# A conditioned attention and Mamba block: the condition's products moved into the first batch's Q, K and V, and the clip of dt moved to ScalarE

## The edit

1. Start: x of batch 0 is GpSimd's first transfer, wq and wk are loaded ahead of the condition's weights, and the first batch's norm, Q, K and V begin without the condition. The condition's 80 products stand after front step 24 and its 16 transposes after step 30. The five 512-column chunks of the condition go to column groups 0, 32, 64, 96 and 0 of TensorE's array (output partitions) instead of all to group 0. The buffers of the weights, rows and biases move so that they do not overlap the front's. Zeroing area_acc waits for the products.
2. Each batch: TensorE transposes x_dbl for C after all transposes of U rather than after the second, into banks 4 and 5. project_dt(1) stands after tile 4 rather than tile 2. VectorE no longer clips: ScalarE computes r = Relu(16 - b - p), then Exp(16 - r) in place of Exp(min(p + b, 30)).

```diff
-            sp.wait_ge(s_erb.sem, 1)
-            sp.dma_start(gate_rows, erow[:, 4 * D:5 * D]).then_inc(s_gate.sem, 16)
-            sp.wait_ge(s_gate.sem, 16)
-            sp.wait_ge(s_pro.sem, PRO)
...
+            sp.dma_start(wq, q_w.rearrange("(k p) c -> p k c", p=P)).then_inc(s_wqk.sem, 16)
+            sp.dma_start(wk, k_w.rearrange("(k p) c -> p k c", p=P)).then_inc(s_wqk.sem, 16)
             for k in range(KE):
                 sp.dma_start(emb_st[:, k, :], emb_w[k * P:(k + 1) * P, :]).then_inc(s_emb.sem, 16)
                 sp.dma_start(ada_st[k], adaT[k * P:(k + 1) * P, :]).then_inc(s_emb.sem, 16)
...
-            load_wq_wk()
             for u in range(QK_UNITS):
                 store_parts(0, u)
                 if QK_UNITS // 2 - 1 <= u < QK_UNITS // 2 - 1 + KD:
                     load_wv(0, u - QK_UNITS // 2 + 1)
+            sp.wait_ge(s_erb.sem, 5)
+            sp.dma_start(gate_rows, cond_part(erow, 4)).then_inc(s_gate.sem, 16)
+            sp.wait_ge(s_gate.sem, 16)
             sp.wait_ge(s_zi.sem, 1)
             sp.dma_start(z_keep, area_acc[:, :]).then_inc(s_zk.sem, 16)
...
         def _(pool):
             pool.sem_inc(s_dbu.sem, s_dbu.first)
+            pool.dma_start(XN, x[0:1, :, :].rearrange("a (n p) d -> p (a n) d", p=P)).then_inc(s_xn.sem, 16)
...
-            pool.wait_ge(s_pro.sem, PRO)
...
-            load_next(0)
-            pool.memset(area_acc[:, :], 0.0).then_inc(s_zi.sem, 1)
             pool.wait_ge(*n0.xhat.at(0, NT))
             load_mask(0)
+            pool.wait_ge(s_er.sem, 1)
+            pool.memset(area_acc[:, :], 0.0).then_inc(s_zi.sem, 1)
...
                 def soft(n):

-                    act.wait_ge(*s_dm.at(b, n + 1))
-                    nc.scalar.activation(dtmp[:, n % DL, :], dtmp[:, n % DL, :], ACT.Exp).then_inc(s_de.sem, 1)
+                    act.wait_ge(*s_dp.at(b, n + 1))
+                    nc.scalar.activation(dtmp[:, n % DL, :], banks(DT_BANK[n % DL]), ACT.Relu, scale=-1.0,
+                                         bias=below_cap[:, n:n + 1]).then_inc(s_dm.sem, 1)
+                    act.wait_ge(*s_dm.at(b, n + 1))
+                    nc.scalar.activation(dtmp[:, n % DL, :], dtmp[:, n % DL, :], ACT.Exp, scale=-1.0, bias=cap[:, 0:1]
+                                         ).then_inc(s_de.sem, 1)
...
-                    if n == 1:
-                        dve.wait_ge(*s_ct.at(b, 1))
-                        v.tensor_copy(C_nat[:, :, :], banks(2).rearrange("p (n c) -> p n c", n=NT)[:, :, DTR + NS:XD]
-                                      ).then_inc(s_cn.sem, 1)
-                        clip(0)
-                    if n == 3:
-                        clip(1)
...
                 dt_and_dtu(0)
-                clip(2)
+                dve.wait_ge(*s_ct.at(b, 1))
+                v.tensor_copy(C_nat[:, :, :], banks(4).rearrange("p (n c) -> p n c", n=NT)[:, :, DTR + NS:XD]
+                              ).then_inc(s_cn.sem, 1)
                 dt_and_dtu(1)
-                clip(3)
+                dve.wait_ge(*s_cn.at(b, 1))
                 scan(0, 0, 0, 0)
...
-                clip(4)
-                clip(5)
                 add(0, NS - 1, 0)
...
-                clip(6)
                 scan(1, 0, 0, 0)
                 dt_and_dtu(6)
-                clip(7)
...
+            def cond_products():
+                pe.wait_ge(s_silc.sem, 1)
+                pe.wait_ge(s_emb.sem, 16 * 2 * KE)
+                for k in range(KE):
+                    for c in range(5):
+                        at = 32 * (c % 4)
+                        w = emb_st[:, k, c * D:(c + 1) * D] if c < 2 else ada_st[k][:, (c - 2) * D:(c - 1) * D]
+                        last = mm(ps[at:at + B, c // 4, :], silu_c[:, k, :], w, k, KE - 1)
+                last.then_inc(s_er.sem, 1)
...
             for e in range(NS * DL):
                 front_step(0, e)
+                if e == COND_STEP:
+                    cond_products()
+                if e == COND_STEP + 6:
+                    cond_columns()
+            pe.wait_ge(s_pro.sem, PRO)
...
                     if n == 1:
                         pe.wait_ge(*s_xde.at(b, 1))
-                        for m in range(NT):
-                            last = nc.tensor.transpose(ps[:, 2 + m // 4, (m % 4) * P:(m % 4 + 1) * P],
-                                                       xdT[:, m * P:(m + 1) * P], ident[:, :])
-                        last.then_inc(s_ct.sem, 1)
                         project_dt(0)
-                    if n == 2:
-                        pe.wait_ge(*s_cn.at(b, 1))
+                    if n == 4:
                         project_dt(1)
+                pe.wait_ge(*s_ai.at(b, NT - 1))
+                for m in range(NT):
+                    last = nc.tensor.transpose(ps[:, 4 + m // 4, (m % 4) * P:(m % 4 + 1) * P],
+                                               xdT[:, m * P:(m + 1) * P], ident[:, :])
+                last.then_inc(s_ct.sem, 1)
                 pe.wait_ge(*s_ai.at(b, NT))
...
                 project_dt(2)
+                pe.wait_ge(*s_cn.at(b, 1))
                 project_dt(3)
```

More of the change, by code:

```diff
@@ L64 @@
 NORM_AT = 4
+COND_STEP = 24
 NEXT_STATS = ((0, 1), (2, 3), (4, 5), (6,), (), (7,), (), ())
@@ L144, in columns @@
     return slice(i, i + n) if isinstance(i, int) else bass.ds(i, n)
-PRO = 10
+PRO = 12
+CAP = 16.0
 COLS = {}
@@ L278, in build @@
         warm = sb("warm", [P, 1])
+        below_cap, cap = sb("below_cap", [P, ND]), sb("cap", [P, 1])
         z_st = sb("z_st", [P, 512])
@@ L282, in build, with cond_part @@
         emb_st = area_h[:, :].rearrange("p (k c) -> p k c", k=KE)
-        ada_st = [area_acc[:, k * 3 * D:(k + 1) * 3 * D] if k < 5 else area_u[:, (k - 5) * 3 * D:(k - 4) * 3 * D]
+        ada_st = [area_acc[:, k * 3 * D:(k + 1) * 3 * D] if k < 5 else
+                  area_u[:, NT * D + (k - 5) * 3 * D:NT * D + (k - 4) * 3 * D] if k < 7 else area_s[:, 0:3 * D]
                   for k in range(KE)]
[L285 to L288, removed]
+        silu_c = area_dt[:, 3 * T:3 * T + KE * B].rearrange("p (k b) -> p k b", k=KE)
+        condc = area_dt[:, 3 * T + KE * B:3 * T + 2 * KE * B].rearrange("p (k b) -> p k b", k=KE)
+        def cond_part(area, c):
+            at = 32 * (c % 4)
+            return area[at:at + B, c // 4 * D:(c // 4 + 1) * D]
+        erow = area_s[:, 3 * D:5 * D]
+        ebias = area_s[:, 5 * D:7 * D]
         one_plus = area_dt[:, 1024:1024 + KD * B].rearrange("p (k b) -> p k b", k=KD)
@@ L433, in _ @@
             sp.dma_start(condc, condT.rearrange("(k p) b -> p k b", p=P)).then_inc(s_par.sem, 16)
-            sp.dma_start(ebias[:, 0:2 * D], emb_b.partition_broadcast(B)).then_inc(s_par.sem, 16)
-            sp.dma_start(ebias[:, 2 * D:5 * D], ada_b.partition_broadcast(B)).then_inc(s_par.sem, 16)
+            for c in range(5):
+                row = emb_b[c * D:(c + 1) * D] if c < 2 else ada_b[(c - 2) * D:(c - 1) * D]
+                sp.dma_start(cond_part(ebias, c), row.partition_broadcast(B)).then_inc(s_par.sem, 16)
             sp.dma_start(wdt[0:DTR, :], dtT).then_inc(s_par.sem, 16)
+            sp.dma_start(wq, q_w.rearrange("(k p) c -> p k c", p=P)).then_inc(s_wqk.sem, 16)
+            sp.dma_start(wk, k_w.rearrange("(k p) c -> p k c", p=P)).then_inc(s_wqk.sem, 16)
             for k in range(KE):
@@ L744, in _ @@
             act.sem_inc(s_ev.sem, s_ev.first)
-            act.wait_ge(s_par.sem, 16 * 5)
+            act.wait_ge(s_par.sem, 16 * 8)
             nc.scalar.activation(silu_c, condc, ACT.Silu).then_inc(s_silc.sem, 1)
@@ L795, in copy_unit @@
                 nc.scalar.activation(hi_st[u % STAGE], ps[:, bank, :], ACT.Identity, bias=bias).then_inc(s_hi.sem, 1)
-            act.wait_ge(s_gate.sem, 16)
-            act.wait_ge(s_pro.sem, PRO)
             for hf in range(2):
@@ L806, in _ @@
                 copy_unit(0, i, low)
+            act.wait_ge(s_pro.sem, PRO)
             for b in range(B):
@@ L981, in _ @@
             dve.sem_inc(s_acc.sem, s_acc.first)
[L983 to L1008, removed]
             def row_stats(N, src, n):
@@ L1045, in _, with by_b, chan @@
                 shift_of(n0, 0, hf)
+            dve.wait_ge(s_er.sem, 1)
+            for c in range(5):
+                at = 32 * (c % 4)
+                v.tensor_tensor(cond_part(erow, c), ps[at:at + B, c // 4, :], cond_part(ebias, c), ALU.add
+                                ).then_inc(s_erb.sem, 1)
+            dve.wait_ge(s_ec.sem, 1)
+            v.tensor_copy(ecol.rearrange("p s k b -> p s (k b)"), ps[:, 2:6, 0:KD * B]).then_inc(s_pro.sem, 1)
+            dve.wait_ge(s_pro.sem, 1)
+            at = 1
+            for scale_i, shift_i, w, bb_, gain, shift in ((0, 1, "sw", "sb", gain0, shift0), (3, 2, "lg", "lb", gain1, shift1)):
+                def by_b(a):
+                    return a[:, :].rearrange("p (b k) -> p k b", k=KD)
+                def chan(name):
+                    return col(name, 0, KD).unsqueeze(2).to_broadcast([P, KD, B])
```

(41 more changed lines are left out.)

## What the kernel has to compute

```python
# layer 0: attention over the channels-last x, 16 heads of 32
xn = layer_norm(x, norm_w, norm_b)
q, k, v = xn @ q_w + q_b, xn @ k_w + k_b, (xn @ v_w + v_b) * mask
y = softmax(q @ k.T + (1 - mask) * -1e6) @ v           # per head
scale, shift = split(silu(emb) @ emb_w + emb_b, 2)     # the condition, 2 x 512
h = layer_norm(y, sb_norm_w, sb_norm_b) * (1 + scale) + shift
x = x + silu(h) @ out_w + out_b
# layer 1: Mamba, 1024 inner channels, 16 states
shift, scale, gate = split(silu(c) @ ada_w.T + ada_b, 3)   # the condition, 3 x 512
xn = layer_norm(x, ln_g, ln_b) * (1 + scale) + shift
x_in, z = split(xn @ in_proj_w.T, 2)
u = silu(causal_conv(x_in, conv_w) + conv_b)
dt_r, B, C = split(u @ x_proj_w.T, [64, 80])
dt = softplus(dt_r @ dt_proj_w.T + dt_proj_b)
h_t = h_(t-1) * exp(dt_t * A) + dt_t * u_t * B_t       # a scan over 1024 tokens
y_t = h_t . C_t + u_t * D
return x + gate * ((y * silu(z)) @ out_proj_w.T)
```

## Baseline

| what | before |
|---|---|
| median of 3 runs (range) | 6619.38 us (6618.05 to 6626.11) |
| the profiled execution: time, span | 6618.08 us, 6616.3 us |
| TensorE busy | 6091.8 us (92%) |
| VectorE busy | 5758.6 us (87%) |
| ScalarE busy | 4575.9 us (69%) |
| GpSimd busy | 3036.3 us (46%) |
| mean granted TensorE clock | 0.949 of full speed |
| chain that ended last | PE 68%, DVE 21%, issue 5%, POOL, DMA and ACT 2% each |

### Profiler output for the unedited kernel

The page is one execution under the profiler, slowest core; times in us unless marked ns, Lnnn a source line. Parts: engine busy times, 40 slices in busy tenths (PEclk is TensorE's granted clock), DMA queues, the critical chain, the costliest instruction groups (busy, mean ns, idle before and its releaser), DMA issues.

```text
span 6616.3 us, 114602 instructions
## 1 busy us (share of the span) xinstructions
PE 6091.8 (92%) x43104; PEld 3972.8 (60%) x43104; DVE 5758.6 (87%) x7083; ACT 4575.9 (69%) x6560; POOL 3036.3 (46%) x1538
## 2 busy tenths in 40 slices
PE   5998999988999889989899899998899988999877
PEld 2774558645585556845577455774558655685554
DVE  0797999889997999969999799988999789996995
ACT  2775678667786677857778467866778667785653
POOL 0104881068701786019830388105871078601883
PEclk8999999999999999999999999999999999999967
DMA  3535885357834678247863488535784467824764
GB/s 144 172 96 163 204 204 156 115 166 199 237 106 143 166 204 233 85 143 185 216 190 101 146 207 207 160 109 165 195 219 129 136 165 199 240 72 146 178 147 129
DMA packets 326517, 1087.52 MB, mean 164 GB/s; under 512 B 49944, under 2 KB 50072, under 8 KB 286960
## 3 DMA queue, kind: packets, MB, share of 16 engines
q1 hardware_dynamic: 245728, 656.81, 31.0%
q0 software_dynamic: 61840, 390.09, 26.2%
q10 hardware_dynamic: 18432, 33.56, 1.5%
HBM read 570.16 MB, written 241.71 MB: 123 GB/s over the span
## 4 chain that ended last, share of the span: by engine, by line
PE 68%; DVE 21%; issue 5%; POOL 2%; DMA 2%; ACT 2%; SPq 1%; DVEq 0%; ACTq 0%; POOLq 0%
PE ps L1251 39%; DVE area_h L1172 13%; PE ps L1359 13%; PE ps L1509 8%; DVE area_acc L1182 4%; PE ps L1300 3%; POOL area_s L693 2%; PE ps L1302 1%; PE ps L1272 1%; DVE area_dt L1160 1%; DVE area_h L1139 1%; PE ps L1433 1%; PE ps L1456 1%; DVE area_acc L1147 1%; DMA k_stack<-qk_keep 1%
## 5 line engine op out<-in xcount | busy, mean ns | idle before, releaser
L693 POOL TENSOR_TENSOR area_s<-area_u,area_s 128x1024 f32<-128x1024 f32 x1024 | 2495.1, 2450 | 602.2 <-DVE area_u L1163 370.0
L1172 DVE TENSOR_TENSOR_SCAN area_h<-ps,area_s 128x1024 f32<-128x1024 f32 x1024 | 2332.7, 2278 | 18.4 <-POOL area_s L693 17.1
L1509 PEld LDWEIGHTS ps<-ident,area_h 128*128 128x128 f32 x8192 | 984.5, 150 | 776.7 <-DVE area_acc L1182 431.8
L1509 PE MATMUL ps<-ident,area_h 128*128 128x128 f32 x8192 | 1192.0, 293 | 207.2 <-DVE area_acc L1182 142.3
L814 ACT ACTIVATE area_s<-area_s,negmax 128x1024 f32<-128x1024 f32 x1024 | 1179.0, 1151 | 251.4 <-DVE negmax L1068 242.8
L1068 DVE CUSTOM_DVE_ANT_0 area_s<-ps,area_dt 128x1024 f32<-128x1024 f32 x1024 | 1242.8, 1215 | 102.6 <-PE ps L1251 102.1
L892 ACT ACTIVATE ps<-area_dt,negA 128x1024 f32<-128x1024 f32 x1024 | 1146.2, 1119 | 241.3 <-DVE area_h L1172 100.8
L681 POOL TENSOR_TENSOR area_s<-area_s 128x1024 f32<-128x1024 f32 x64 | 161.5, 2524 | 2302.3 <-ACT area_s L867 2302.3
L876 ACT ACTIVATE area_w<-ps,C_nat 128x512 f32<-128x512 f32 x1024 | 703.6, 687 | 688.0 <-PE ps L1509 680.5
L1359 PE MATMUL ps<-ident,area_s 128*128 128x128 f32 x8192 | 1062.0, 272 | 0.4
L1359 PEld LDWEIGHTS ps<-ident,area_s 128*128 128x128 f32 x8192 | 955.1, 141 | 139.2 <-issue 5.2
(11 more groups left out here) (124 smaller groups left out, 5294.8 us busy)
## 6 DMA issues: line engine op xcount, KB each, us to landing
area_acc<-area_w POOLq DMA_DIRECT2D x256, 1024.0 KB, 7.6
area_s<-b_rows SPq DMA_DIRECT2D x256, 512.0 KB, 4.3
q_stack<-qk_keep SPq DMA_DIRECT2D x512, 128.0 KB, 2.8
k_stack<-qk_keep SPq DMA_DIRECT2D x512, 128.0 KB, 3.1
area_s<-z_keep SPq DMA_DIRECT2D x72, 512.0 KB, 5.0
qk_keep<-q_stack SPq DMA_DIRECT2D x128, 256.0 KB, 4.6
qk_keep<-k_stack SPq DMA_DIRECT2D x128, 256.0 KB, 4.8
y_keep<-area_acc POOLq DMA_DIRECT2D x8, 4096.0 KB, 14.8
```

The source lines that it names most:

```text
L693: pool.tensor_tensor(dbu[:, dl % 2, :], U[:, k // (NS * DL) * DL + dl, :], bb[:, q, :], ALU.mult).then_inc(s_dbu.sem, 1)
L1172: v.tensor_tensor_scan(out=hs[:, q, dl, :], data0=banks(2 * (dl % 2)), data1=dbu[:, dl % 2, :], initial=0.0, op0=ALU.mult, op1=ALU.add).th ...
L1509: last = nc.tensor.transpose(ps[:, 4 + n % 2, dl * P:(dl + 1) * P], hs[:, r % 2, dl, n * P:(n + 1) * P], ident[:, :])
```

## Timing with the edit

Run time went down by 1.2%.

| | before | after |
|---|---|---|
| median (range), runs | 6619.29 us (6618.05 to 6626.11), 4 | 6545.17 us (6538.09 to 6551.12), 4 |
| ratio | | 0.9884, 95% interval 0.9872 to 0.9897 |
| profiled execution: time, span | 6618.08, 6616.3 us | 6538.09, 6536.3 us |
| TensorE, VectorE, ScalarE busy | 6091.8, 5758.6, 4575.9 us | 6059.7, 5687.8, 4648.2 us |
| mean granted TensorE clock | 0.949 | 0.954 |

The profiled execution of after is its fastest. Against the profiled one of before it saves 80.0 us; the medians differ by 74.1.

What follows compares the result with a forecast made beforehand. It took the start's chain of waits before the first scores and, in each batch, an almost gapless VectorE as bounds: 6619 - 60 - 44 = 6515 us, raised to 6522 for transfer waits, between 6498 and 6553.

Steps and rivals of the forecast that it cites:

- The start, forecast 60 us: Before the first scores: x loads first and 119 us of norm, Q, K and V follow; scores near 149, 60 us saved.
- x's landing at 20 us: First transfer of its queue at the start: x, sharing the engines with about 12 MB of weights, lands at 20 us.
- the condition at 7.3 us plus 2: Condition in the middle of TensorE's order: two slots per k, 8 x 2 x 0.455 = 7.3 us, some 2 for transposes and gaps.
- The mis-sized term: Condition's products on TensorE: 80 products in 36.37 us, so 0.455 us each; in four column groups four go at once.
- The forecast that the condition's weights have landed by the time they are needed: At the start: the condition's weights have long landed when the scores start near 149 us.
- Each batch ahead of the first scans, forecast 4 us: Four clips of VectorE, 5.1 us, go; project_dt(0) and project_dt(1) holding up D*u's transposes give about 1 back: 4 us saved.
- The second half's start, forecast 1.5 us saved: In each batch, ScalarE's Relu, about 1.06 us, stands in series where VectorE's clip stood; only about 1.5 us saved.
- the forecast of 44 us for the batches: All eight batches: 5.5 us saved in each, 8 x 5.5 = 44 us.
- less 7 for losses: Across the batches: some of the gain lost in waits for transfers, raising the forecast time from 6515 to 6522 us.

## Review

### Why the prediction was right, and where its sum was not

The measured 6545.17 us lie within the range of 6498 to 6553 us that was given, 23 us above the point of 6522. The main cause of the outcome is the start: with x loaded first and the condition's products in column groups in the middle of the first batch's Q, K and V, the first scores start at 147.0 us instead of 208.8. The start alone took the kernel from 6621.2 to 6561.9 us (59.3 us), the batches' part alone to 6607.6 (13.6 us), and both together gave 74.1.

- **The start, forecast 60 us, measured 61.8.** The mechanism was right, and so was the sum, but the sum by luck: two errors cancel. I put x's landing at 20 us, because it shares the transfer engines with 12 MB of weights; it landed at 14.1, after 12.7 us. The 13.7 us that x took before had been a shared transfer already, beside wq and wk (2 MB more, issued 0.2 us before and 0.2 us after it), so sharing called for no extra time over it. And I put the condition at 7.3 us plus 2; it took 14.0 plus 0.4.
- **The mis-sized term: 40 products, not 80.** The condition has 8 k by 5 chunks. The chain's x80 counts records, and a float32 product of 512 columns leaves two. So one product costs 36.37/40 = 0.91 us, and two slots for each of 8 k are 14.5 us; measured were 14.0. (The 36.37 hold 1.8 us of a slow start. With 34.6/40 = 0.865 us, from the run with one column group, 16 slots are 13.8 us.) The description of the change says 80 as well, and is wrong in the same way. The mechanism held: with all products in one group they took 34.6 us in the same place, and the kernel 6567.8 us, 22.7 more. That is a factor of 2.5, not 4, since the fifth chunk shares group 0 with the first. The Trainium skill, on the page "TensorEngine Tiling (Array Packing)", section "Overview", gives a speedup of up to 4 times where a product's small dimension is at most 32, here its 8 output columns; in the runs, five chunks on four groups gave 2.5.
- **The forecast that the condition's weights have landed by the time they are needed.** Right: in the changed kernel the last of them, issued at 25.7 us, landed 19.8 us later, and the products start at 63.5. With the products put ahead of the front instead, TensorE waited for the weights until 45.6 us, the first batch's norm, Q, K and V began at 61.4 and not at 26.7, and the kernel took 6568.0 us.
- **Each batch ahead of the first scans, forecast 4 us, measured 3.4.** The D*u stage takes 2.2 us less; the stretch to the first scan 1.2 us less, though two of VectorE's clips of dt (2.4 us on the chain) are gone from it. The copy of C, which the change moves there, takes 0.28 us. The rest is a hold that the forecast did not have: the second dt*u takes 2.23 us instead of 1.23. The timelines of before, 594 to 604 us, and of after, 526 to 550 us (start, us, engine, line; GpSimd is POOL):

```profile
594.86 2.35 POOL L693 TENSOR_TENSOR area_s<-area_u,area_s 128x1024 f32<-128x1024 f32 x1 [21.62 <-DVE area_u L1163]
...
597.06 1.23 DVE L1163 TENSOR_TENSOR area_u<-area_u,area_dt 128x1024 f32<-128x1024 f32 x1
```

After the change:

```profile
531.11 2.35 POOL L704 TENSOR_TENSOR area_s<-area_u,area_s 128x1024 f32<-128x1024 f32 x1 [19.98 <-DVE area_u L1169]
...
532.31 2.23 DVE L1169 TENSOR_TENSOR area_u<-area_u,area_dt 128x1024 f32<-128x1024 f32 x1
```

  After the change GpSimd's first product with B ends at 533.46, and VectorE's dt*u, started 1.15 us before that, ends 1.08 us after it. So it is in all eight batches (2.23 to 2.24 us, ending 1.08 us after GpSimd's). Before the change a clip of 1.2 us stood between the two dt pairs, so that the same instruction started at most 0.16 us before GpSimd's end (in two batches, right at it) and took 1.23 to 1.24 us. The clip had filled time that is now a hold: 1.0 us a batch. The Trainium skill, on the page "SBUF — State Buffer", section "Who interferes with whom", says that a VectorE instruction with two inputs in SBUF, the on-chip memory, contends with a GpSimd instruction that reads it; the trace agrees, here with a hold of 1.0 us.
- **The second half's start, forecast 1.5 us saved, measured 0.85 lost in the profiled run, 1.1 to 1.3 in others.** This step failed in sign. I had written that Relu "stands in series where VectorE's clip stood". It does not stand in the same place: VectorE clipped tiles 6 and 7 ahead of a scan and, under that scan, ScalarE did Exp and Ln in 2.2 us, so that dt followed the scan with no wait. Now ScalarE starts Relu only when its own decay tile is done and needs 3.3 us for three steps, 1 us longer than the 2.28 us of the scan; VectorE waits 1.94 and 1.03 us, and the four scans take 17.4 us instead of 15.6. In the stage ahead of that scan 1.1 us are saved, and not by clips 4 and 5: they had run in time in which VectorE waited for TensorE. In the last stretch, where VectorE has no gap, 1.6 us went: clip 6 (1.2 us), and a hold of 0.4 us of the kind above, since the dt*u there overlapped GpSimd's product before and took 1.64 us in all eight batches, and takes 1.23 now; 0.5 us came back ahead of it, where VectorE's add starts later. With the four late clips back on VectorE and all else as changed, both stages are before's again (the 1.64 us too) and the kernel takes 6533.7 us, 11.4 less than the change beside it, of which 6.8 to 8.5 us are seen in this stretch. The line of the longer dt*u before, in the timeline 780 to 806 us:

```profile
794.29 2.35 POOL L693 TENSOR_TENSOR area_s<-area_u,area_s 128x1024 f32<-128x1024 f32 x1 [9.74 <-DVE area_u L1163]
...
796.10 1.64 DVE L1163 TENSOR_TENSOR area_u<-area_u,area_dt 128x1024 f32<-128x1024 f32 x1
```

- **Why the changed kernel's times spread, in part.** In the changed kernel the stretch ahead of the second half's first scan takes 14.8 us or about 16.8, and the longer ones have TensorE at half clock (granted clock 0.81 over the stretch, against 1.00). There was one such batch in the profiled run, two when it was repeated, three with the batches' part alone, with one column group and with the condition's products ahead; none before the change, with the start alone, or with the late clips back. One such batch costs some 2 to 3 us, its remaining scans counted in. Of the 7.1 us by which the repeated run's stretch from the first mask to the last scan is longer than the profiled run's, this stage and the scans behind it hold 3.6; 3.0 lie in the attention stretches and 0.6 in the first half's scans, and what they come from stays open. That ScalarE's longer chain brings the dip, through the idle time that it gives TensorE, is the likely reading, since the dips went with it; no run took the idle time away by itself.

So the forecast of 44 us for the batches, less 7 for losses, was the term that was too large: 13.6 were measured. The largest part of what is missing is the second half's start, where 12 us in all were forecast as saved and 7 to 10 were lost between ScalarE and VectorE; about 5 us are missing ahead of the first scans, where the hold by GpSimd alone cost 8. The rest lies in stages that the change did not touch, and no run shows why. That transfers take some of the gain, as I had written, no run shows.

### What to carry to other kernels

When work moves from a busy engine to an idler one, ask at each place what else runs while it is done: VectorE's clips that hid in its waits saved nothing by going, and on ScalarE they made a three-step chain longer than the scan that had covered two. Move only those instances that stand gapless on the bottleneck engine, and check what the freed engine now runs into; here a clip of 1.2 us went, the next instruction ran into a GpSimd instruction, and 1.0 us came back as a hold. And count what a row's "x" counts: records are not always instructions of the program, and the shapes in the source say how many there should be.

### What the runs showed of the hardware that was not expected

- A float32 matmul of 128x512 shows as two records, 0.43 us apart at full clock, so 0.86 us each in a gapless run.
- The column groups do not keep step. The timeline of after, 59 to 78 us, a few of TensorE's lines:

```profile
63.52 0.60 PE L1255 MATMUL ps<-area_h,area_dt 128*8 128x512 f32 x2
63.53 0.60 PE L1255 MATMUL ps<-area_acc,area_dt 128*8 128x512 f32 x2
63.95 0.60 PE L1255 MATMUL ps<-area_h,area_dt 128*8 128x512 f32 x2
63.97 1.01 PE L1255 MATMUL ps<-area_acc,area_dt 128*8 128x512 f32 x3
64.39 0.59 PE L1255 MATMUL ps<-area_h,area_dt 128*8 128x512 f32 x1
64.40 1.01 PE L1255 MATMUL ps<-area_acc,area_dt 128*8 128x512 f32 x3
...
65.24 1.02 PE L1255 MATMUL ps<-area_h,area_dt 128*8 128x512 f32 x2
66.10 0.59 PE L1255 MATMUL ps<-area_acc,area_dt 128*8 128x512 f32 x1
```

  area_h holds the weights of chunks 0 and 1, area_acc those of 2 to 4. Four first passes start within 0.02 us, four second passes 0.43 us later. At 64.4 us chunk 4 in group 0 starts together with the next k's products in the other three groups, and that k's chunk 0 follows alone at 65.24, in group 0: by the records a product that is issued later starts ahead of one that waits for its group. Each k takes 1.72 us, the four passes of group 0.
- TensorE's first products were slower. Where the condition's products are its first work, before the change and with them put ahead of the front, the first five records of a column group stand 0.81 to 0.86 us apart and the later ones soon 0.43, although the granted clock of the stretch reads 1.00. It shows in the sums: 36.4 us against 34.6 in one group, 15.8 against 14.0 in four.
- x's 2 MB, from GpSimd's queue, landed after 12.4 to 13.6 us in the start alone, the change and the run with one column group, beside the weights, and after 13.7 us before the change, beside wq and wk only. The condition's weights, behind wq and wk and beside x, landed at 45.5 us instead of 33.0; these three are 4 MB more, which at the 408 GB/s of 14 to 26 us would be 10 us by estimate.
